# Sorted expert blocks in one stream, and the scan's decay rows read back from DRAM

### What is the reference?

```python
# x: (2, 2048, 128) float32
x = layernorm(x + mamba2(x))        # in-projection, 4-tap conv, chunked selective scan, gate, out-projection
x = layernorm(x + moe_a(x))         # 8 experts of width 64, top 2, all computed densely
x = layernorm(x + attention(x))     # no softmax: ((x Wq^T) x^T) x, so a 128x128 Gram matrix per batch is enough
x = layernorm(x + moe_b(x))         # 8 experts of width 512, top 2

# inside the scan, for each chunk and head:
A_cs = cumsum(dt * A)                                # over the chunk's steps
Lmat = tril(exp(A_cs[:, None] - A_cs[None, :]))      # needs A_cs as a row and as a column
state = exp(A_cs[-1]) * state + increment(chunk)     # from chunk to chunk
y = Y_diag(Lmat, ...) + C @ (state_before * exp(A_cs))

# moe_b, for each expert e:
out += w_e[:, None] * (relu(x @ w1[e].T + b1[e]) @ w2[e].T + b2[e])
```

### Which lines change?

It does six things.

- The decay rows (A_cs along the free axis, on all partitions) were a product of `ones` and `dAU`, a tile that GpSimd made of the triangle and the steps. Now all of them are transposed once, written to DRAM (`cs_d`) and read back for each tile with a broadcast over partitions into `rows`, two buffers; ScalarE reads them there and no longer in PSUM.
- `state` has two buffers. The last chunk's update writes chunk 0 of the next tile's buffer, where before it wrote `carry`, which VectorE copied.
- The two bias products with `bu_r` become one with twice as many rows: the gates are transposed in two copies.
- (SSD, 6) and (MOE, 4) change places in TensorE's table of a round.
- The expert blocks of both batches are one stream of 30: the turning and splitting of the second batch's first blocks come while the first batch's last ones are computed. The sorter of batch 1 and what leads to it are spread over more quarters, and its logits and normalization move from VectorE to GpSimd, which does all of them and the 32 scatters before anything else.
- The gathers of batch 0: eight before the first indirect store, then three behind each block's store; before they began three blocks later and eight came behind the last store. `ORDER` is now 0 to 7, so that four tiles are summed within the stream and four behind it, where it was three and five.

```diff
 # a round
-    ((MOE, 4, 2), (SSD, 6, 1)),
+    ((SSD, 6, 1), (MOE, 4, 2)),
...
-QS = QA + 13
+PREP = tuple(QA + 2 + (3 * i + 1) // 2 for i in range(NCHUNK // 4))
+QS = PREP[-1] + 5
...
-        ORDER = (0, 1, 2, 4, 5, 6, 7, 3)
-        SUM_AT = {NBK + 7: 0, NBK + 10: 1, NBK + 12: 2}
+        ORDER = tuple(range(NT))
+        SUM_AT = {NBK + 3: 0, NBK + 6: 1, NBK + 9: 2, NBK + 11: 3}
...
 # SyncE, rounds
+            def load_rows(t):
+                if t >= 2:
+                    sp_.wait_ge(s_exp, 2 * (t - 1))
+                sp_.dma_start(rows[t % NB][:], cs_d[CH * t:CH * (t + 1), :, :].partition_broadcast(P)
+                              ).then_inc(s_rows[t % NB], 16)
             for t in range(NT):
                 tile(t, t % NB)
+                if t == 0:
+                    sp_.wait_ge(s_csT, 1)
+                    sp_.dma_start(cs_d.rearrange("n h q -> (n h) q"), csT[:]).then_inc(s_csd, 16)
+                    sp_.wait_ge(s_csd, 16)
+                    load_rows(0)
+                if t + 1 < NT:
+                    load_rows(t + 1)
...
 # SyncE, experts
-            for b in range(NB):
-                last = NBK * (b + 1)
-                for n in range(NBK * b, last):
-                    if n % NBK == 0:
-                        load_x(n)
-                        load_x(n + 1)
-                    e = load_up(n)
-                    if n + 2 < last:
-                        load_x(n + 2)
-                    if 3 <= n < NBK + 3:
-                        store_y(n - 3)
-                    load_down(n, e)
+            load_x(0)
+            load_x(1)
+            last = NB * NBK
+            for n in range(last):
+                e = load_up(n)
+                if n + 2 < last and (n + 2) // NBK == n // NBK:
+                    load_x(n + 2)
+                if 3 <= n < NBK + 2:
+                    store_y(n - 3)
+                load_down(n, e)
+                if n + 2 < last and (n + 2) // NBK != n // NBK:
+                    load_x(n + 2)
+                if n == NBK + 1:
+                    store_y(NBK - 1)
...
 # TensorE, scan
-                    pe.matmul(ps[(2, 5)[h]][:, :], ones, dAU[:, h, :, :], start=True, stop=True
-                              ).then_inc(s_ssd, 1)
...
 # TensorE, first mixture
-                        pe.matmul(ps4[5][:, c, :], gT[:, q], bu_r[:, 0, :], start=False, stop=False)
-                        mm = pe.matmul(ps4[5][:, c, :], gT[:, q], bu_r[:, 1, :], start=False, stop=True)
+                        mm = pe.matmul(ps4[5][:, c, :], gT[:, q], bu_r[:], start=False, stop=True)
...
 # ScalarE, scan
-                    act.wait_ge(s_ssd, 10 * t + (S_ROW0, S_ROW1)[k])
+                    act.wait_ge(s_rows[b], 16 * (t // NB + 1))
...
-                        ins = S.activation(E[:, k, c, :], ps4[(2, 5)[k]][:, c, :], ACT.Relu, scale=-1.0,
+                        ins = S.activation(E[:, k, c, :], rows[b][:, c, k, :], ACT.Relu, scale=-1.0,
...
 # VectorE
-                    s_state.inc(V.tensor_copy(state[:, :, 0, :], carry[t // (NT // NB)][:]))
...
-                    advance(sort, {0: 7, 1: 6, 2: 4, 3: 6, 5: 7, 6: 7, 7: 5, 8: 5}.get(q - QS, 0))
+                    advance(sort, {0: 7, 1: 6, 3: 4, 4: 6, 6: 4, 7: 4, 8: 4, 9: 4, 10: 4, 11: 4}.get(q - QS, 0))
...
 # GpSimd, rounds
-                    L.tensor_tensor(dAU[:, h, :, :], tri.unsqueeze(1).to_broadcast([P, CH, P]),
-                                    cur[b][:, :, h, K_DA:K_DA + 1].to_broadcast([P, CH, P]), ALU.mult
-                                    ).then_inc(s_dAU, 1)
...
 # GpSimd, experts
-                for n in range(NB * NBK):
-                    for g in range(TC // 2):
-                        if (QA + 4 + g) // FT == n:
-                            norm3(TC // 2 + g)
-                    if n >= NBK + 1:
-                        put_y(n - 1)
-                    if 3 <= n - NBK < 11:
-                        get_y(3 * (n - NBK - 3), 3 * (n - NBK - 2))
-                    if 5 <= n < 13:
-                        scatter(1, 4 * (n - 5), 4 * (n - 4))
+                for g in range(TC // 2):
+                    norm3(TC // 2 + g)
+                scatter(1, 0, 2 * TC)
+                get_y(0, 2 * CH)
+                for n in range(NBK + 1, NB * NBK):
+                    put_y(n - 1)
+                    lo = 2 * CH + 3 * (n - NBK - 1)
+                    if lo < 2 * TC:
+                        get_y(lo, lo + 3)
                     if n in SUM_AT:
                         ln_pool(pool, "ln4", TURN[SUM_AT[n]])
                 put_y(NB * NBK - 1)
-                get_y(24, 32)
-                for u in ORDER[3:]:
+                for u in range(NT // NB, NT):
                     ln_pool(pool, "ln4", TURN[u])
```

More of the change, by code:

```diff
@@ L44 @@
 C_TOK = C_E + NE
-C_COLS = C_TOK + TC
+C_HALF = C_TOK + TC
+C_COLS = C_HALF + 2
 class Steps:
@@ L166, in build_kernel @@
 def build_kernel(nc, x, xT, W_inT, conv_w, conv_b, A_log, dt_bias, D_skip, W_outT, w_gate, WdT, bd,
-                 Wu, bu, Wq, router_wT, w1T, w2T, bias, const, sel, pad, out, wd, xs_d, ys_d):
+                 Wu, bu, Wq, router_wT, w1T, w2T, bias, const, sel, pad, out, wd, cs_d, xs_d, ys_d):
     ctx = ExitStack()
@@ L203, in build_kernel @@
         tokid = const_sb[:, C_TOK:C_TOK + TC]
+        first, second = (const_sb[0:4 * NE, C_HALF + k:C_HALF + k + 1] for k in range(2))
         Win_hi, Win_lo = sb("Win_hi", [P, 640], F32R), sb("Win_lo", [P, 640], F32R)
@@ L232, in build_kernel @@
         cur = [sb(f"cur{b}", [P, CH, H, 5]) for b in range(NB)]
-        dAU = sb("dAU", [P, H, CH, P])
+        rows = [sb(f"rows{b}", [P, CH, H, P]) for b in range(NB)]
+        csT = sb("csT", [NCHUNK * H, P])
         E = sb("E", [P, H, CH, P])
@@ L238, in build_kernel @@
         M = E
-        state = sb("state", [N, H, CH, P])
-        carry = [sb(f"carry{b}", [N, H, P]) for b in range(NB)]
+        state = [sb(f"state{b}", [N, H, CH, P]) for b in range(NB)]
+        carry = sb("carry", [N, H, P])
         yd = xs
@@ L305, in build_kernel @@
         h1 = [acc[:, 0, :], acc[:, 1, :], raw[:, 0, 0:TILE], raw[:, 1, 0:TILE]]
-        h1_hi = [x_hi[0][:], x_hi[1][:], Win_hi[:, 0:TILE], sb("h1_hi3", [P, TILE], F32R)[:]]
-        h1_lo = [x_lo[0][:], x_lo[1][:], Win_lo[:, 0:TILE], sb("h1_lo3", [P, TILE], F32R)[:]]
-        yT = [dAU[:, b, :, :].rearrange("p c q -> p (c q)") for b in range(2)]
+        h1_hi = [x_hi[0][:], x_hi[1][:], Win_hi[:, 0:TILE], Wd_hi[:]]
+        h1_lo = [x_lo[0][:], x_lo[1][:], Win_lo[:, 0:TILE], Wd_lo[:]]
+        yT = [rows[0][:, :, :, :].rearrange("p c h q -> p (c h q)")[:, b * TILE:(b + 1) * TILE] for b in range(2)]
         ysb = [E[:, b, :, :] for b in range(2)] + [v[:, h, :].rearrange("p (c q) -> p c q", c=CH)
@@ L334, in build_kernel @@
         s_xhi, s_xlo = sem("s_xhi"), sem("s_xlo")
-        s_cur, s_dAU = sem("s_cur"), sem("s_dAU")
+        s_cur = sem("s_cur")
+        s_csT, s_csd, s_rows = sem("s_csT"), sem("s_csd"), [sem(f"s_rows{b}") for b in range(NB)]
         s_proj = sem("s_proj")
@@ L345, in build_kernel @@
         s_ssd = sem("s_ssd")
-        S_TX0, S_ROW0, S_TX1, S_ROW1, S_TB, S_SC, S_INC0, S_INC1, S_Y0, S_Y1 = range(1, 11)
+        S_TX0, S_TX1, S_TB, S_SC, S_INC0, S_INC1, S_Y0, S_Y1 = range(1, 9)
         s_cs = sem("s_cs")
@@ L501, in back @@
                     sp_.wait_ge(*kept(n))
-                if u >= 5:
-                    sp_.wait_ge(s_ln["ln4"][0].sem, s_ln["ln4"][0].per * TURN[u - 5] + 2)
+                sp_.wait_ge(s_ln["ln4"][0].sem, s_ln["ln4"][0].per * TURN[u - 4] + 2)
                 sp_.dma_start(yl[u], ys_d[b][0:2 * T, :].rearrange("(s p c) q -> p s c q", s=2, p=P)
@@ L510, in store @@
                 sp_.dma_start(out[:, CH * u:CH * (u + 1), :], o_sb[r % 4]).then_inc(s_out[r % 4], 16)
-            for b in range(NB):
-                last = NBK * (b + 1)
-                for n in range(NBK * b, last):
-                    if n % NBK == 0:
-                        load_x(n)
-                        load_x(n + 1)
-                    e = load_up(n)
-                    if n + 2 < last:
-                        load_x(n + 2)
-                    if 3 <= n < NBK + 3:
-                        store_y(n - 3)
-                    load_down(n, e)
[L524 to L527, removed]
+            load_x(0)
[12 more added lines that the diff above has]
+                    store_y(NBK - 1)
+                if n - 4 in SUM_AT:
+                    store(SUM_AT[n - 4])
+            store(NT // NB - 1)
             for u in range(NT // NB, NT):
                 back(u)
-            for u in ORDER[3:]:
+            for u in range(NT // NB, NT):
                 store(u)
@@ L816, in ssd @@
                     if h == 0:
-                        pe.wait_ge(s_exp, 2 * t + 2)
+                        if t == 0:
+                            pe.wait_ge(s_p0["act"], 4)
+                        if t >= 1:
+                            pe.wait_ge(s_state.sem, s_state.per * t)
```

(97 more changed lines are left out.)

91 lines of the change are left out of this document (45 added, 46 removed).

### What does the profiler show before the change?

How to read it: one execution, slowest core, us unless ns; L and a number is a source line. 1 busy time by engine, 2 the same in 40 slices (tenths; PEclk the granted TensorE clock), 3 DMA queues, 4 the chain that set the end, 5 groups by cost and what they waited for, 6 DMA issues and landing times.

```text
span 666.1 us, 9067 instructions
## 1 busy us (share of the span) xinstructions
PE 522.8 (78%) x2614; PEld 406.4 (61%) x2614; DVE 429.5 (64%) x1208; ACT 368.8 (55%) x735; POOL 344.9 (52%) x426
## 2 busy tenths in 40 slices
PE   3667799999999998785876896899969996785500
PEld 2645577767777767574745774688747885564300
DVE  3838788888888887677241488866654665464333
ACT  3253645566666655551130486598965985665404
POOL 0264644564646463753774061377000677777774
PEclk9678787999898999797565699899997997887855
DMA  7221505050405050400112544599736785653252
GB/s 239 72 63 41 176 8 177 9 176 8 160 9 177 8 177 9 146 1 12 41 50 92 174 161 134 171 299 299 233 125 219 249 248 166 188 195 118 76 173 79
DMA packets 30656, 85.93 MB, mean 129 GB/s; under 512 B 6608, under 2 KB 7008, under 8 KB 29232
## 3 DMA queue, kind: packets, MB, share of 16 engines
q1 hardware_dynamic: 25616, 75.00, 35.1%
q0 software_dynamic: 4992, 10.36, 4.8%
HBM read 61.62 MB, written 30.79 MB: 139 GB/s over the span
## 4 chain that ended last, share of the span: by engine, by line
PE 43%; POOL 19%; DVE 15%; issue 13%; ACT 6%; DMA 2%; SPq 0%; DVEq 0%; POOLq 0%; ACTq 0%
POOL y_back L1823 9%; PE ps L916 6%; PE ps L410 4%; PE ps L411 3%; PE ps L412 3%; PE ps L853 3%; POOL xs L1836 2%; PE ps L821 2%; ACT x L579 2%; PE ps L794 2%; DVE acc L1361 2%; PE ps L1042 2%; POOL rstdln L571 2%; PE ps L1039 2%; PE ps L1040 1%
## 5 line engine op out<-in xcount | busy, mean ns | idle before, releaser
L1814 POOL DMA_INDIRECT x_sorted<-x,pos x64 | 62.9, 983 | 50.9 <-DVE le L69 23.7
L1823 POOL DMA_INDIRECT y_back<-z,did x44 | 44.4, 1010 | 65.8 <-DVE z L1578 53.5
L1617 DVE TENSOR_TENSOR x_lo<-acc,x_hi 128x512 fp32r<-128x512 f32 x60 | 41.1, 685 | 42.8 <-ACT x_hi L1269 42.8
L579 ACT ACTIVATE x<-x,shiftln,rstdln 128x128 f32<-128x128 f32 x80 | 32.9, 488 | 57.8 <-POOL shiftln L573 57.8
L1361 DVE SCALAR_TENSOR_TENSOR acc<-raw,convw_sb,acc 128x512 f32<-128x512 f32 x72 | 60.5, 843 | 6.5 <-ACT raw L1133 5.2
L410 PE MATMUL ps<-wst,stage 128*128 128x512 f32 x120 | 52.4, 437 | 0.0
L411 PE MATMUL ps<-wst,stage 128*128 128x512 f32 x120 | 49.8, 415 | 0.0
L412 PE MATMUL ps<-wst,stage 128*128 128x512 f32 x120 | 49.8, 415 | 0.0
L916 PE MATMUL ps<-Wu_sb,h 128*128 128x128 f32 x256 | 44.0, 324 | 5.2 <-DVE h L1472 5.2
L916 PEld LDWEIGHTS ps<-Wu_sb,h 128*128 128x128 f32 x256 | 38.1, 227 | 10.3 <-DVE h L1472 7.1
L1265 ACT ACTIVATE acc<-ps,bsel 128x512 f32<-128x512 f32 x60 | 42.0, 700 | 2.0 <-PE ps L412 2.0
(11 more groups left out here) (279 smaller groups left out, 1595.0 us busy)
## 6 DMA issues: line engine op xcount, KB each, us to landing
stage<-w_split SPq DMA_DIRECT2D x60, 512.0 KB, 4.6
w_split<-wst SPq DMA_DIRECT2D x8, 1024.0 KB, 10.2
xg<-x_sorted SPq DMA_DIRECT2D x30, 264.0 KB, 3.2
x_sorted<-in_pad SPq DMA_DIRECT2D x6, 1056.0 KB, 8.4
y_back<-z SPq DMA_DIRECT2D x9, 256.0 KB, 2.9
wraw<-in_w1T SPq DMA_DIRECT2D x8, 256.0 KB, 8.3
wraw<-in_w2T SPq DMA_DIRECT2D x8, 256.0 KB, 10.3
x_sb<-in_x SPq DMA_DIRECT2D x8, 256.0 KB, 2.8
```

The costliest lines, as they stand in the source:

```text
L579: ins = nc.scalar.activation(x[:, c, :], x[:, c, :], ACT.Identity, scale=stats[k][t % len(stats[k])][2][:, c:c + 1], bias=shift[k][t % len ...
L1617: V.tensor_tensor(h1_lo[i], h1[i], h1_hi[i].bitcast(F32), ALU.subtract).then_inc(s_hlo, 1)
L1814: L.indirect_dma_start(xs_d[b][:, :], bass.IndirectOffsetOnAxis(ap=pos[b][:, k, c:c + 1], axis=0), x3[b][:, c, :], None).then_inc(s_scat, 16)
L1823: L.indirect_dma_start(ys_d[b][:, :], bass.IndirectOffsetOnAxis(ap=did[n % RD][:, c:c + 1], axis=0), ysb[n % RY][:, c, :], None).then_inc( ...
```

### How long did it take before?

| | before |
|---|---|
| median of 3 runs | 666.03 us |
| time of the profiled execution | 667.91 us |
| span of its trace | 666.1 us |
| PE (TensorE matmul) busy | 522.8 us (78%) |
| DVE (VectorE) busy | 429.5 us (64%) |
| ACT (ScalarE) busy | 368.8 us (55%) |
| POOL (GpSimd) busy | 344.9 us (52%) |
| DMA | 85.93 MB, mean 129 GB/s |
| chain that ended last, by engine | PE 43%, POOL 19%, DVE 15%, issue 13%, ACT 6%, DMA 2% |

### What happened to the run time?

About level: a run takes 0.41% less time than it did.

The kernel after took 664.36 us in the median (661.81 to 675.13), against 666.97 us for the kernel before timed beside it; the ratio is 0.9959 with a 95% interval of 0.9941 to 0.9978. It is faster by 0.4%, some 2.7 us, where 28 us were forecast, and it lies outside the range of 625 to 655 us. The profiled executions have spans of 664.6 and 666.1 us. Medians here are over all runs of a kernel, while the ratios go by the runs in the chip's faster state alone, so a ratio is not the quotient of two medians.

The account below looks back on a forecast made before the run. It took TensorE to bound the rounds and GpSimd's indirect DMA issue the second half of the experts. From 666.0 us it took 17 (rounds), 8.5 (joined stream) and 2.5 (tail): 638, rounded to 639 us, range 625 to 655.

Parts of the forecast that it names:

- 17 us had been counted: Rounds: about 60% of the 28.4 us of TensorE work removed would shorten them, 17 us (8 to 24).
- TensorE is the limit of the rounds, VectorE close behind: Rounds: TensorE was taken as the limit, busy 42.76 of 45 us, with VectorE at 40.33.
- The term of 28.4 us: Rounds: TensorE work removed, decay-row products 18.6 us plus second bias product 9.8 us, some 3.5 us per round.
- may cost a little: Joined expert streams: the later sorter's scatter ends near the sixteenth block's load; 638 us was rounded to 639.
- The prediction's way to slower: Late scatter stalls TensorE, GpSimd's chain starts 15 us later, VectorE and DRAM take the rounds' gain: near 672 us; slower 0.04.
- The prediction's mechanism: Second half of the experts: GpSimd's unbroken indirect DMA issue, about 1.26 us each, decides the joined stream's gain, 8 to 9 us.
- 10 + 76 + 30 + 12 = 128 us: GpSimd's chain: 8 first gathers 10 us, 15 blocks' stores 76, 24 gathers 30, four normalizations 12.
- 499 us: GpSimd's chain: its first gathers start near this time, when the first stream's last block is kept.
- its term: Tail behind the last store: 30 us loses one of five normalizations, 2 to 3 us.
- the few us that the prediction allowed: First round: only there can the decay rows' DMA cost a few us; later tiles' rows should be hidden.

### Why was the prediction wrong?

The direction was right and the size wrong by a factor of ten: 28 us were forecast, 2.7 us came. The main cause is that the TensorE work taken out of the rounds, counted as 28 us, shortened them by 0.6 us up to the first scatter of batch 0, where 17 us had been counted. The work was some 19 us. Three things took it: waiting for VectorE, a lower clock, and the new order of two pieces. A fourth, the seam of the two expert streams, took part of what the joined stream won.

In four steady rounds, cut where the gate product of the first mixture ends and where the out-projection begins, these are the sums of the first halves (gate product to out-projection), the second halves, and the whole (us):

| | first halves | second halves | four rounds |
|---|---|---|---|
| kernel before | 47.9 | 83.4 | 131.3 |
| kernel after with the old order of the two pieces | 46.7 | 84.1 | 130.8 |
| kernel after | 52.1 | 83.1 | 135.2 |

So of some 9.6 us of work taken from these four rounds (2.4 us a round, as worked out below), 0.5 us came out in the old order, and the new order made it a loss of 3.9 us.

**The step "TensorE is the limit of the rounds, VectorE close behind".** It was read from one window over a whole round (42.76 us of 45 busy), and an average hides two halves with different limits. From the end of the gate product to the out-projection the kernel before takes 11.9 us, with VectorE idle for only 0.4 us and TensorE for 0.8 us: both are limits. From the out-projection to the next gate product it takes 20.4 to 21.3 us, and there TensorE alone is the limit. With TensorE's order put back as it was, the rest of the change took that first half only to 11.7 us; TensorE's idle time in it doubled to 1.7 us. With four VectorE instructions in that half shortened as well, which leaves a part of the SiLU out, the half fell to 10.65 us and the same kernel from 660.6 to 649.6 us; the kernel before with the same cut only fell from 667.3 to 664.9 us. So in the first half most of the saved TensorE work became waiting for VectorE.

**The term of 28.4 us.** It was too large. It added busy times of matmuls, and these overlap. On the chain that ended last, one decay-row product (two records) took 1.10 or 0.86 us and the second bias product (L918) 0.11 us, where its mean busy time is 305 ns:

```profile
195.99 1.10 PE ps L794 x2
...
200.02 0.86 PE ps L794 x2
```

```profile
178.60 0.25 PE ps L917
178.86 0.11 PE ps L918
178.97 0.59 PE ps L865 x4
```

By these, 8 x (1.10 + 0.86) + 32 x 0.11 = 19.2 us were taken out, 2.4 us a round and not 3.5; this is an estimate from rows at full clock. The Trainium skill, in "Perfetto Trace Analysis", section "Identifying the Most-Contended Engine", says that the busy share of matmuls is not a good measure of how close a kernel is to roofline, because they are pipelined; the rows here show the overlap, 0.11 us beside 305 ns.

**The clock, which the prediction left out of the rounds.** In the second half, where TensorE is the limit, the granted clock was at its lower level (1.2 GHz and not 2.4) for 0 to 3.4 us a round in the kernel before and for 3.4 to 6.8 us in the kernel after with the old order. Over four rounds this half took 83.4 us before and 84.1 us there, though some 1.3 us of work a round (one decay-row product and four bias products) was gone from it. The rows show it: first one such half of the kernel before at full clock, then one of the kernel after with the old order at a mean of 0.84, then one with the VectorE instructions shortened as well, at full clock:

```profile
131.40:151.80 20.40, 19.54 (x123) 14.96 (x124) 16.94 (x42) 13.15 (x30) 12.45 (x15) 1.00 0.46 144
```

```profile
191.10:212.90 21.80, 21.13 (x117) 16.69 (x118) 16.82 (x41) 12.58 (x28) 10.52 (x13) 0.84 0.46 159
```

```profile
157.00:176.40 19.40, 18.36 (x119) 14.22 (x118) 16.91 (x44) 13.38 (x32) 10.84 (x13) 1.00 0.49 164
```

At full clock this half is a us shorter than before, 19.4 against 20.4 us. By these rows the lower clock cost 84.1 - 4 x 19.4 = 6.5 us in four rounds, against 83.4 - 4 x 20.4 = 1.8 us in the kernel before: an estimate of 4.7 us more, where the work taken out would have given 4 x 1.0 us at full clock.

Why the clock stood lower stays open. Idle time in the first half is one candidate: it was 1.7 us instead of 0.8, and with only the new order in the kernel before, the work unchanged and this idle time at 2.3 us, the mean clock of four rounds fell from 0.97 to 0.91. But with the VectorE instructions shortened the idle time was 0.8 us again, and the mean clock rose only from 0.92 to 0.93, with second halves at 0.84 among them. So idle time there is not the whole cause. The Trainium skill ("TensorE: Matmul & The Clock Gate", section "What's actually happening") says that the clock has two levels and follows how busy the engine has been. The added idle time of the new order agrees with that; over four rounds, a busy share of 95% went with a mean clock of 0.97 in the kernel before and of 0.93 with the VectorE instructions shortened.

**The new order of two pieces on TensorE, which the prediction did not price.** The second part of the product that gives h in the first mixture, (MOE, 4), now comes last before the tail. ScalarE's relus of that product stand in its program ahead of the second layer norm, for which the tail waits; so they begin only when TensorE has nothing left to do. TensorE waits 2.3 us a round where it waited 0.7 us. This is one such place in the kernel after:

```profile
188.21 0.24 PE ps L417
...
188.47 0.69 ACT h L1214
...
189.21 0.56 issue
189.76 1.65 ACT x L598 x4
...
191.45 0.79 PE ps L948 x4
```

Alone, in the kernel before, this exchange costs 13.4 us (680.35 against 666.99). In the kernel after, putting the old order back gave 3.8 us in the medians and 5.8 us at the first scatter, and took 4.4 us from four rounds.

**The seam of the two streams.** The prediction said that a late scatter "may cost a little"; it cost 8.7 us. The scatter of batch 1 started at 433.5 us (426.6 before), behind a sorter spread over more quarters, and SyncE waited 9.5 us for it with the next block's weights in its queue behind the load that needs it. The loss is the distance between the turned results of the 12th and the 13th block, 15.1 us where it was 6.4. With the sorter earlier alone the loss fell only to 4.8 us. The prediction's way to slower held both this and a gain of the rounds taken by VectorE, and put it at 672 us with a small chance; both came, but GpSimd's chain still began earlier than before, not 15 us later. With the sorter earlier and the old order the kernel took 660.0 us, and with the weights moved ahead of the waiting load as well 651.1 us; about 6.5 us of that difference can be put down to the seam, by how much earlier GpSimd's chain began there.

**What was right.** The second half of the expert stream is held by GpSimd's nearly unbroken issue of indirect DMAs: from the first store on GpSimd waited for another engine only once, 1.4 us. The prediction's mechanism held there, with a size a little low: from the first gather to the beginning of the last store it took 133 us, where the terms give 10 + 76 + 30 + 12 = 128 us; an issue cost about 1.36 us on average, and not 1.26. And the chain began at 504.4 us and not at 499 less the 17 us of the rounds. Those 22 us and the 5 us of the issues, less 1.5 us that the tail gave beyond its term, are the miss of the total, some 26 us. The tail fell by 4.0 us, where 2 to 3 were said. No wait of ScalarE for the decay rows shows in the steady rounds, so their way through DRAM is hidden; they land 5.0 us after the issue in the median. In the first round ScalarE waited for them once, 5.3 us, the few us that the prediction allowed.

### What carries over to other kernels?

A busy share over a whole round does not say what a saving is worth: cut the round where engines hand over to each other and read the idle time of each in every piece; where two are idle for less than a us, a saving needs work to leave both. Price a pipelined matmul by the distance between starts on the chain, not by its busy time, and price a change in an in-order program by who stands behind the moved piece on the other engines. In an in-order DMA queue, put a load that may wait long behind the loads that don't need what it waits for.

### What did the runs show of the hardware that was not expected?

With fewer matmuls the granted clock of the steady rounds fell, from a mean of 0.97 to 0.90, or to 0.92 with the old order: less work on TensorE did not mean the same work faster. With less VectorE work in the round as well it rose only to 0.93, though TensorE was then busy 95% of the four rounds, as in the kernel before.

Two kernels with the same rounds differed by 4.4 us in the trace at the first expert block (360.1 and 355.7 us; at the first scatter, 306.1 and 303.0 us). Single profiled executions of this kernel can't settle differences of that size; medians or ratios are needed.
